# Scores of the second query tile as three float32r products instead of one float32 product

## What was changed

The second query tile's product of 128 queries with 256 keys is no longer one float32 matmul. ScalarE copies the rotated keys (128x256) and the second half of the rotated queries (128x128) to float32r tiles, GpSimd subtracts these from the values and keeps the rest as low parts, and TensorE adds up high x high, high x low and low x high. The score now waits for the low parts (`qk_lo_ready`) instead of the add (`roped`). In GpSimd's order the low parts of head n + 1 stand between the add of n + 1 and the scaling of n; in ScalarE's the copies stand behind the exponentials of n. The first query tile stays one float32 product.

```diff
+            qT_hi, _ = place("l0_qT_hi", [P, R0, P], F32R)
+            qT_lo, _ = place("l0_qT_lo", [P, R0, P], F32R)
+            kT_hi, _ = place("l0_kT_hi", [P, 2, SEQ], F32R)
+            kT_lo, _ = place("l0_kT_lo", [P, 2, SEQ], F32R)
...
+            def units_of(n):
+                return ([place_of(n) - 1] if n % R0 == 0 else []) + [place_of(n)]
+
+            def parts_of(u):
+                g, h = ORDER[u]
+                if h is None:
+                    return kT[:, g % 2, :], kT_hi[:, g % 2, :], kT_lo[:, g % 2, :]
+                return qT[:, h, P:SEQ], qT_hi[:, h, :], qT_lo[:, h, :]
...
# GpSimd
+                    def keep_low(p, u):
+                        pool.wait_ge(qk_hi_ready, p * PROJ0 + (u + 1))
+                        value, hi, lo = parts_of(u)
+                        subtract_high(nc.gpsimd, lo, value, hi).then_inc(qk_lo_ready, 1)
+
                     def turn_of(p, more):
                         for n in range(HEADS0):
                             if n + 1 < HEADS0:
-                                if (n + 1) % R0 == 0:
-                                    add_rope(p, place_of(n + 1) - 1)
-                                add_rope(p, place_of(n + 1))
+                                for u in units_of(n + 1):
+                                    add_rope(p, u)
+                                for u in units_of(n + 1):
+                                    keep_low(p, u)
                             s = n % 2
                             pool.wait_ge(sum_inverted, p * HEADS0 + (n + 1))
...
# ScalarE
+                    def keep_high(p, u):
+                        act.wait_ge(roped, p * PROJ0 + (u + 1))
+                        value, hi, lo = parts_of(u)
+                        nc.scalar.activation(hi, value, ACT.Copy).then_inc(qk_hi_ready, 1)
...
                             nc.scalar.activation(prob[:, s, P:3 * P], ps[:, SCORE + s, P:3 * P], ACT.Exp, bias=rowmax[:, s, 1:2],
                                                  scale=SCALE0, accum_out=rowsum[:, s, 1:2]).then_inc(exped, 1)
+                            if n + 1 < HEADS0:
+                                for u in units_of(n + 1):
+                                    keep_high(p, u)
...
# TensorE
                         def score(n):
                             g, s = n // R0, n % 2
-                            pe.wait_ge(roped, p * PROJ0 + (place_of(n) + 1))
+                            pe.wait_ge(qk_lo_ready, p * PROJ0 + (place_of(n) + 1))
...
-                            nc.tensor.matmul(bank[:, P:3 * P], q[:, P:SEQ], k_, start=True, stop=False)
+                            product(bank[:, P:3 * P], (qT_hi[:, n % R0, :], qT_lo[:, n % R0, :]),
+                                    (kT_hi[:, g % 2, :], kT_lo[:, g % 2, :]), True, False)
```

More of the change, by code:

```diff
@@ L263, in layer0_attention @@
             roped = sem("l0_roped")
+            qk_hi_ready = sem("l0_qk_hi_ready")
+            qk_lo_ready = sem("l0_qk_lo_ready")
             scored = sem("l0_scored")
@@ L370, in turn_of @@
                         if more:
[L371 to L375, removed]
+                            for u in range(2):
+                                add_rope(p + 1, u)
+                            for u in range(2):
+                                keep_low(p + 1, u)
+                    for u in range(2):
+                        add_rope(0, u)
+                    for u in range(2):
+                        keep_low(0, u)
                     each_pair(pool, turn_of)
@@ L524, in turn_of @@
                             keep_out_high(n)
+                        if more:
+                            keep_high(p + 1, 0)
+                            keep_high(p + 1, 1)
                     for b in range(BATCH):
@@ L531, in _ @@
                                 cut(kind, s, k)
+                    keep_high(0, 0)
+                    keep_high(0, 1)
                     each_pair(act, turn_of)
```

## The computation

```python
B, T, _ = x.shape
q = jnp.einsum('bth,oh->bto', x, Wq).reshape(B, T, NUM_HEADS, HEAD_DIM).transpose(0, 2, 1, 3)
k = jnp.einsum('bth,oh->bto', x, Wk).reshape(B, T, NUM_KV_HEADS, HEAD_DIM).transpose(0, 2, 1, 3)
q = q * cos + _rotate_half(q) * sin
k = k * cos + _rotate_half(k) * sin
qg = q.reshape(B, NUM_KV_HEADS, G, T, HEAD_DIM)
scale = 1.0 / math.sqrt(HEAD_DIM)
scores = jnp.einsum('bkgtd,bksd->bkgts', qg, k) * scale
...
scores = jnp.where(causal, scores, -jnp.inf)
attn = jax.nn.softmax(scores, axis=-1)
out = jnp.einsum('bkgts,bksd->bkgtd', attn, v)
...
return jnp.einsum('bto,ho->bth', out, Wo)
```

## Where the time went without the edit

| | |
|---|---|
| median of 3 runs | 2133.07 us (2127.04 to 2139.97) |
| span of the profiled execution | 2136.7 us |
| TensorE matmul, busy | 1860.8 us (87%) |
| VectorE, busy | 1123.0 us (53%) |
| ScalarE, busy | 747.7 us (35%) |
| GpSimd, busy | 495.4 us (23%) |
| PE busy within 300 to 760 us, first attention | 446.62 of 460 us, granted clock 1.00 |

### Profiler output for the unedited kernel

One profiled execution on the slowest core, in us unless ns is written; L12 is line 12 of the kernel. 1 busy time (PEld: TensorE's weight loads), 2 busy tenths in 40 slices (PEclk: granted clock), 3 DMA queues, 4 the chain that ended last, 5 costly groups with the idle time before them and its releaser, 6 DMA issues. The chain is left out here.

```text
span 2136.7 us, 35903 instructions
## 1 busy us (share of the span) xinstructions
PE 1860.8 (87%) x13350; PEld 1483.8 (69%) x13350; DVE 1123.0 (53%) x2691; ACT 747.7 (35%) x1785; POOL 495.4 (23%) x782
## 2 busy tenths in 40 slices
PE   6999999999999975888887688888999878887897
PEld 5888888888898863555554455556888745555786
DVE  5767477476757643455536444456322244445654
ACT  3333243233423322344431255434111135543422
POOL 2343243233324322111101222101111211110111
PEclk9999999999999977899988799998999989999899
DMA  4010101101010012000000400001000110000000
GB/s 163 1 45 1 56 1 45 53 4 45 1 45 1 1 50 82 2 2 2 0 2 17 163 2 2 1 2 40 1 1 0 68 56 2 2 1 2 1 20 20
DMA packets 12381, 53.83 MB, mean 25 GB/s; under 512 B 2052, under 2 KB 4100, under 8 KB 8900
## 3 DMA queue, kind: packets, MB, share of 16 engines
q1 hardware_dynamic: 12228, 51.80, 6.4%
HBM read 49.10 MB, written 2.10 MB: 24 GB/s over the span
## 5 line engine op out<-in xcount | busy, mean ns | idle before, releaser
L887 DVE TENSOR_REDUCE rowmax<-ps 128x4 f32<-128x512 f32 (+1 forms) x192 | 175.1, 951 | 26.3 <-PE ps L1121 25.1
L493 ACT ACTIVATE l_probT<-ps 128x384 f32<-128x384 f32 x128 | 63.0, 492 | 339.6 <-PE ps L582 339.6
L1032 ACT ACTIVATE probT<-ps 128x768 f32<-128x768 f32 x192 | 148.6, 808 | 87.8 <-PE ps L1144 86.9
L356 POOL TENSOR_TENSOR l_qT<-l_qT,l_t_sin 128x256 f32<-128x256 f32 x128 | 93.5, 730 | 338.0 <-DVE l_t_sin L415 338.0
L201 PE MATMUL ps<-l_xT_hi,l_wq_hi 128*128 128x256 f32 x512 | 153.4, 300 | 0.0
L1140 PE MATMUL ps<-masks,ident_bf 128*128 128x256 bf16 x384 | 110.4, 292 | 47.3 <-DMA qsT<-negmaxT 28.4
L902 DVE COPY oT<-ps 128x256 f32<-128x256 f32 x96 | 40.8, 425 | 209.1 <-PE ps L1159 208.4
L203 PE MATMUL ps<-l_xT_hi,l_wq_lo 128*128 128x256 f32 x512 | 145.2, 284 | 0.0
L202 PE MATMUL ps<-l_xT_lo,l_wq_hi 128*128 128x256 f32 x512 | 145.1, 283 | 0.0
L1117 PE MATMUL ps<-masks,ident_bf 128*128 128x256 bf16 x384 | 107.2, 292 | 37.4 <-DVE rowmax L887 24.6
L1144 PE MATMUL ps<-qsT,ksT 99*128 99x256 bf16 (+1 forms) x768 | 125.2, 260 | 0.0
(11 more groups left out here) (311 smaller groups left out, 5072.7 us busy)
## 6 DMA issues: line engine op xcount, KB each, us to landing
l_wo<-l_wo_dram SPq DMA_DIRECT2D x10, 1024.0 KB, 8.2
l_wq<-l_wq_dram SPq DMA_DIRECT2D x8, 1024.0 KB, 5.6
l_w<-l_w_dram SPq DMA_DIRECT2D x1, 5504.0 KB, 16.8
l_qkv<-l_qkv_dram SPq DMA_DIRECT2D x2, 1536.0 KB, 6.9
l_w<-l_w_dram SPq DMA_DIRECT2D x1, 2816.0 KB, 21.7
x<-x_dram SPq DMA_DIRECT2D x8, 256.0 KB, 6.4
l_wv<-l_wv_dram SPq DMA_DIRECT2D x4, 512.0 KB, 3.5
l_wk<-l_wk_dram SPq DMA_DIRECT2D x8, 256.0 KB, 2.7
```

The source lines that it names most:

```text
L356: nc.gpsimd.tensor_tensor(dst, dst, t_sin[:, u % 2, :], ALU.add).then_inc(roped, 1)
L887: nc.vector.reduce_max(out_, s[:, :, :, 0:(i + 1) * P], AX.X).then_inc(maxed, 1)
L1032: nc.scalar.activation(probT[:, e % 4, :], ps[:, bank:bank + 2, :].rearrange("p a t -> p (a t)")[:, 0:3 * SEQ], ACT.Exp, scale=SCALES[a]). ...
```

## Expected

TensorE and a chain across engines were taken to bound each head together, without slack. 88 x 0.8 + 28 x 1.15 is 103 us; about 5 us of existing waits vanish, so 2133 becomes about 2231 us, range 2190 to 2265.

## On the chip

The edit cost 5.0% of the run time.

| | before | after |
|---|---|---|
| median | 2136.15 us (2127.04 to 2139.97, 4 runs) | 2240.79 us (2235.5 to 2242.28, 4 runs) |
| ratio | | 1.0501 (95% interval 1.0475 to 1.0527) |
| span of the profiled execution | 2136.7 us | 2233.7 us |
| TensorE matmul, busy | 1860.8 us | 1860.8 us |
| ScalarE, busy | 747.7 us | 785.6 us |

A forecast was written before the change was run, and what follows sets the result against it.

The forecast's parts named there:

- TensorE and the chain of the other engines arrive together at the score: In a settled head, GpSimd's add and TensorE's work end together; slack before the score is about 0.1 us or none.
- The saving on TensorE: Three float32r products (0.36 us) replace the two-pass float32 product (0.52 us with mask product), saving roughly 0.1 us a head.
- The added steps: Between add and score: copy 0.315 us, subtraction 0.45 us, two hand-overs; 0.9 us, all exposed, 0.8 us net a head.
- The plain heads, with the fourth head of each pair: 88 heads, each slower by 0.8 us net from the copy and subtraction before the score.
- The first head of a unit: Keys' low part stands ahead of the query's on GpSimd, 0.73 us; 1.15 us net, counted for 28 heads.
- the first three heads of each pair: Value projections were to hide the wait for the low parts there, so no cost was counted.
- The 5 us of waits that were to vanish: About 5 us of waits that TensorE already had were to vanish in the added wait.
- The clock did react to the gaps: The clock may react to the gaps; given as a reason for the range, without its own size.
- The rival that the new steps hide behind the output projection and the product with the values: Steps hide behind TensorE's work between projection and score; only 128 x 0.1 us saving remains, 2121 us; faster by over 0.5%: 0.04.

## Afterwards

### Why the prediction was right

Main cause: the change puts two steps in series in front of every score, a copy on ScalarE and a subtraction on GpSimd, on a loop between engines that had no slack. Between the end of the rotary add and the start of the score 0.13 us became 1.00 us, TensorE's own part of the score fell from 0.89 to 0.82 us, and a plain head rose from 4.84 to 5.65 us, 0.81 us on each. TensorE's idle time before the scores went from 11.1 to 111.3 us, all of it for the low part of the queries. The median went from 2136.15 to 2240.79 us, ratio 1.0501 (1.0475 to 1.0527), where 2231 us was forecast, in 2190 to 2265.

Point by point (a pair is 32 heads, a unit 4 of them; a plain head is neither the first of a unit nor among the first four of a pair):

- That TensorE and the chain of the other engines arrive together at the score held. It is shown from both sides. With the float32 score restored and nobody waiting for the parts, heads without a weight cut took 4.84 us again; with ScalarE's copies also moved to the end of its turn all plain heads did, and the kernel took 2127.97 us, so that the work of making the parts costs nothing where nobody waits for it. With the subtraction taken off the chain a plain head fell by 0.54 us, from 5.65 to 5.11, which is the subtraction's 0.46 us and a hand-over. That kernel took 2168.46 us.
- The saving on TensorE was forecast at about 0.1 us a head and is 0.07 us. With the three products alone, and no parts made, the kernel took 2127.06 us against 2131.44 of the kernel before on the same chip, ratio 0.9975 (0.996 to 0.999). The first float32r product of a group passes in 0.21 us and the others in 0.12 us (starts at 508.00, 508.21 and 508.32 us, next instruction at 508.44), 0.44 us in all, and not in the 0.36 us that was read where one group follows another without a break.
- The added steps were forecast at 0.9 us with two hand-overs of 0.08 us. The copy took 0.309 us and the subtraction 0.456 us, as the nearest rows had it; the time from add to score grew by 0.87 us.
- The plain heads, with the fourth head of each pair, were forecast at 88 x 0.8, 70 us, and grew by 76 us, 4.6 of it in three heads at a low clock (see below). The first head of a unit was forecast at 1.15 us more for 28 of them, 32 us; the 28 grew by 30.5 us together, 3.0 of it in two heads at a low clock, so that the term itself was about 1.0 us.
- One step failed: the first three heads of each pair were taken as hidden behind the value projections. The wait of the first was, but not those of the second and third: a value projection does lie between their scores, yet their intervals grew by 0.4 to 0.6 us (from 5.19 to 5.58 and 5.75), since the longer chain outlasts it. That is 3.6 us over eight intervals, put at nothing.
- The 5 us of waits that were to vanish came out smaller: TensorE's waits in the attention ahead of anything but a score went from 13.2 to 9.7 us, in part within the heads counted above. Outside those, only 0.8 us was given back (2.4 us less from pair to pair, 1.6 us more before the first score).
- The clock did react to the gaps, as the forecast allowed for in its range. Five intervals of the changed kernel are 1.5 us longer than their peers in the other pairs (7.2 instead of 5.65 us, 8.8 instead of 7.3), 7.5 us in all. In each of the five, and in no other interval of a score to the next within a pair, the granted clock was 0.50 for a stretch (1.2 GHz), right after TensorE had waited 1.3 to 2.0 us for the low part of the queries; the kernel before was granted 1.00 (2.4 GHz) from 40 to 750 us. Not every such wait was followed by it: after one of 2.02 us at 191.2 us the clock stayed at 1.00. What decides between the two cases stays open.
- The rival that the new steps hide behind the output projection and the product with the values is ruled out: TensorE stands idle for 0.78 us before a plain score, with both of these already done.

The forecast was 98 us more. The attention took 109 us more in the profiled execution; the steps above make up the difference of 11. The rest of the program, which the change does not touch, happened to be 12 us shorter there, and the medians differ by 105 us. So the mechanism was right, and that the total came this near is in part luck.

A cause that the prediction didn't have lies beneath the main one. ScalarE runs in order, and its copy waits for the add; the weight cuts behind it are held back, VectorE waits for them, and the next rotation is late. The cut then also meets GpSimd's scaling of the probabilities, and both take longer: with the parts made but awaited by nobody VectorE's subtraction of Wk took 0.70 us in the median, and 0.285 us in the kernel without GpSimd's new subtraction. All this together cost 39 us there (2170.29 against 2131.44; about 3 us of it are two intervals at a granted clock of 0.50), and with the same copies put at the end of ScalarE's turn it cost nothing (2127.97 against 2131.69). In the changed kernel it is mostly covered: a head with a cut of Wq and Wk would take 5.6 us by this loop and takes 5.65 us by the longer chain, so the two costs do not add up. It shows once the chain is made shorter. With only the first query tile's score taken out of the wait, heads without such a cut mostly fell to 5.23 us but those with one stopped at 5.60.

### What to carry to other kernels

Before work is moved from a busy engine to idle ones, look at where the result is awaited: an engine that is 23% busy can still stand on a loop without slack, and then each step in series is paid in full, once per turn, hand-over included. The time from the last instruction of the feeder to the first of the consumer, 0.13 us here with no idle time of the consumer before it, shows that there is no slack; it weighs more than the busy shares. When a wait is put into the order of an in-order engine, everything behind it waits too, so a step that waits late belongs behind the work that others need early. Moving a step also moves what runs beside it, and two steps that were apart can come to meet.

### What the runs showed of the hardware

In the kernel without ScalarE's copies a GpSimd subtraction of 128x128 took 0.455 us in the median and up to 0.996 us where VectorE subtracted two SBUF operands at the same time. The Trainium skill, in "SBUF — State Buffer", section "🔬 SBUF: two separate sides", says that a VectorE instruction with two SBUF inputs and a GpSimd instruction that reads SBUF exclude each other on a shared pair of ports, for the whole instruction. The trace agrees: started 0.01 us after VectorE's weight subtraction of 0.69 us, GpSimd's took 0.99 us and ended 0.31 us after it, instead of taking 0.46 us.

The gain of float32r in this form is small. A float32 product of 256 columns passes in 0.43 us in the product with the values (starts at 506.06 and 506.49 us in the changed kernel), and three float32r products in 0.36 to 0.44 us. The Trainium skill, in "FP8 and Floating Point Precision", section "TensorE Precision Notes", describes true FP32 as four passes of high and low halves through the array. The trace comes near that ratio: 0.43 us is 3.6 times the 0.12 us in which one float32r product in a row passes.
